# Attention with a looked-up feed-forward layer on eight cores: loads in another order with waits between them, one exponential a head, maxima turned by an fp32r matmul

## The chip, the cores and the metric

One Trainium2 chip, two dies of four cores. The program runs on all 8 cores at once; no core talks to another. The time is that of the slowest core in device microseconds, from several executions; one more execution is taken with a profile. A core has TensorE (PE; its weight loads are PEld), VectorE (DVE), ScalarE (ACT), GpSimd (POOL), and SyncE (SP), which here only issues transfers and waits.

## The reference

One pre-norm transformer layer on x of 4 x 512 x 1024, f32:

```python
x = x + attention(layernorm(x))      # 32 heads of 32, causal softmax, biases on q, k, v, out
x = x + ffn(layernorm(x))            # weights looked up in 16-entry tables from 4 bit planes
# attention: scores = q @ k.T / sqrt(32); att = softmax(where(causal, scores, -inf)); att @ v
# ffn: rows whose norm is above 64 would take 256-entry tables instead
```

A pair of cores shares a batch: each core has 256 query tokens (two tiles of 128) and all 512 key tokens (four tiles, its own two first).

## The kernel before

Every f32 product is made of three fp32r matmuls: an operand is split in a high part (ScalarE's copy, rounded to fp32r) and a low part (the rest, by VectorE or POOL), and high x high, high x low and low x high are summed in PSUM. All engines run programs written out by hand; each is strictly in order, and counting semaphores tie them together. What sets the order is thus the place of an instruction in its engine's program.

**Head.** SP issues the loads (lines 433 to 444): token tile 0, the mask rows, tile 1, weight chunk 0 (Q of head group 0), tiles 2 and 3, chunk 1 (K), biases, bit planes ("words") and tables. A chunk has 128 x 1024 words, 512 KB, and goes to one of two raw buffers; from the third on `load_w` waits until the low part of the chunk two before is split off. For each tile VectorE makes the statistics (`x_statistics`, line 859) as it lands, POOL the inverse deviation in six small steps (`rstd`, line 502), VectorE normalizes (`x_normalize`), TensorE turns the tile in eight transposes (`turn_x`, line 1159), ScalarE takes the high part from PSUM (`x_hi`) and VectorE the low part (`x_lows`). POOL also makes the low parts of the first two weight chunks (`split_lo`, line 368): that of chunk 0 ahead of the third tile's deviation, that of chunk 1 ahead of the fourth's. VectorE takes the third tile's statistics between the first two normalizations, and those of the fourth after the low parts of the first two tiles. TensorE's order (line 1182) is: turn tiles 0 and 1, Q of group 0 on its own two tiles (24 matmuls of 256 columns), turn tiles 2 and 3, K of group 0 (48 of 256), then the values of all heads from eight chunks (192 of 512 columns), and Q and K of group 1.

**Heads.** 32 slots follow, one for each head, with three beyond. `scores` makes a head's score rows with the causal mask added (by a bf16 matmul of the mask with an identity), VectorE takes their maxima, POOL writes the negative maxima as two columns of a 128 x 100 block, `fill` with kind "max" (line 1137) turns that block for the two query tiles by f32 transposes, ScalarE copies the turned maxima into the stack of q as further rows, and `scores_turned` (line 1103) makes the scores again with keys on partitions and the maxima subtracted. It computes four products of 256 query columns, in the order of key tiles 0, 2, 1, 3; of tiles 1 and 3 only the second 128 columns are ever used. ScalarE takes two exponentials of them (lines 709 and 710), one of 512 columns and one of the two used blocks of 128, into `probs`, 768 columns. `attend` multiplies with the values in plain f32. Between these, the slots carry the Q and K projections of the next groups, the splits of their weight chunks, and the table look-ups of the feed-forward weights, which VectorE, POOL and ScalarE share. `STEPS_SLOT` projection matmuls belong to one slot, half of them ahead of `scores_turned`.

**Tail.** Output projection, second normalization, feed-forward product, stores.

Of the kernel before, what the change touches and what calls it, by code (L numbers as in the profile page):

```python
# [18 lines left out]
KT = D // P  # L19
GH = P // HD  # L20
PROBS = 3
GROUPS = HEADS // GH
TILES = SEQ // P
OWN = 2
# [150 lines left out]
def build(nc, x, w_chunks, bias_cols, rows, bo, fbias, qweight, lut4, lut8, out):  # L175
    with ExitStack() as es:
        def sb(name, shape, dt=F32):
            return es.enter_context(nc.sbuf_tensor(name, shape, dt))
# [11 lines left out]
        xT_lo = sb("xT_lo", [P, KT, SEQ], F32R)  # L190
        ident = sb("ident", [P, P])
        identb = sb("identb", [P, P], BF16)
        mask_qk = sb("mask_qk", [P, P], BF16)
        mask_kq = sb("mask_kq", [P, P], BF16)
        bias = sb("bias", [P, 3, GROUPS])
# [202 lines left out]
        def _(sp):  # L398
# [31 lines left out]
                for n in range(RAW_LAST, F_CHUNK):  # L430
                    sp.dma_start(raw_chunk(n), w_chunks[n]).then_inc(w_last_loaded[n - RAW_LAST], 16)

            sp.dma_start(x_in[0], x[0:P, :]).then_inc(x_loaded[0], 16)

            sp.dma_start(probs[0][0:ROWS - ROW_MASK, :], rows).then_inc(rows_loaded, 16)
            for t in range(1, TILES):
                sp.dma_start(x_in[t], x[t * P:(t + 1) * P, :]).then_inc(x_loaded[t], 16)
                if t == 1:
                    load_w(0)
            load_w(1)  # L440
            sp.dma_start(bias[:, :, :], bias_cols).then_inc(small_loaded, 16)
            load_words(0)
            sp.dma_start(lut[:, :, :], lut4.rearrange("(o p) j -> p o j", p=P)).then_inc(lut_loaded, 16)
            load_words(1)
# [54 lines left out]
        def _(pool):  # L499
# [46 lines left out]
            pool.iota(shifts[:, 2, :], pattern=[[1, 32]], base=0, channel_multiplier=0).then_inc(tables_done, 1)  # L546
            pool.iota(ones, pattern=[[0, 32]], base=1, channel_multiplier=0).then_inc(tables_done, 1)
            for t in range(TILES):
                if t >= OWN:
                    split_lo(pool, t - OWN)  # L550
                pool.wait_ge(stats_done, t + 1)
                rstd(ln_mv[:, t:t + 1, 1], [ln_rs[:, i, t:t + 1] for i in range(4)])
            pool.tensor_copy(identb[:, :], ident[:, :]).then_inc(consts, 1)

            pool.affine_select(out=mask_qk[:, :], in_=mask_qk[:, :], compare_op=ALU.is_ge, fill=MASKED,
                               base=0, pattern=[[-1, P]], channel_multiplier=1).then_inc(consts, 1)
# [42 lines left out]
        def _(act):  # L599
# [77 lines left out]
            for s in range(SLOTS):  # L677
                if s < HEADS:
                    g, h = divmod(s, GH)

                    act.wait_ge(tr_fill, turned("max", s))
                    act.activation(stack_of[g % 2][ROW_MASK:ROWS, h, 0:QN], tr_ps[ROW_MASK:ROWS, 0:QN], ACT.Copy)\  # L682
                        .then_inc(tr_free, 1)
                for g, m in qk_parts_of_slot(s):
                    qk_hi_part(g, m)
                first, rest = [], []
                for o, j in leaves_of_slot(s):
                    if leaf_engine(o, j) == BY_SCALAR:
                        (rest if j < 4 else first).append((o, j))
                for o, j in first:  # L690
                    leaf(o, j)
                if s % 2 == 0 and 2 <= s <= HEADS:
                    pair = (s - 2) // 2
                    act.wait_ge(pv_done, pair + 1)
                    if pair >= 2:
                        act.wait_ge(tr_fill, turned("heads", pair - 2))
                    act.activation(pair_out[pair % 2][:, :], pv_ps[:, 0:QN], ACT.Copy)\
                        .then_inc(pv_copied, 1)
                for number, kind, index in fills_of_slot.get(s, []):
                    if kind == "group":  # L700
                        act.wait_ge(tr_fill, number + 1)
                        act.activation(attT_hi[:, index, :], tr_ps[:, 0:QN], ACT.Identity,
                                       bias=bias[:, V, index:index + 1]).then_inc(attT_hi_done, 1)
                if s < HEADS:
                    act.wait_ge(st_done, s + 1)
                    if s >= PROBS:

                        act.wait_ge(pv_done, (s - PROBS) // 2 + 1)
                    act.activation(probs[s % PROBS][:, 0:4 * P], st_ps[:, 0:512], ACT.Exp, scale=SCALE)  # L709
                    act.activation(probs[s % PROBS][:, 4 * P:6 * P].rearrange("p (k q) -> p k q", q=P),  # L710
                                   st_ps[:, 512:1024].rearrange("p (k q) -> p k q", q=QN)[:, :, P:QN],
                                   ACT.Exp, scale=SCALE).then_inc(exp_done, 1)
                for use in fills_of_slot.get(s, []):
                    if use[1] == "weights":
                        weights_turned(*use)
                for o, j in rest:
                    leaf(o, j)
                n = chunk_of_slot(s)
                if n is not None:
                    split_hi(n)  # L720
# [33 lines left out]
        def _(dve):  # L754
# [116 lines left out]
            x_statistics(0)  # L871
            x_statistics(1)
            x_normalize(0)
            x_statistics(2)
            x_normalize(1)
            x_lows(0)
            x_lows(1)
            x_statistics(3)
            x_normalize(2)
            x_normalize(3)  # L880
# [171 lines left out]
        def _(pe):  # L1052
# [29 lines left out]
            def scores(s):  # L1082
# [3 lines left out]
                    pe.wait_ge(stacked[h // 2], (g + 1) * 6 * 16)  # L1086
                if s == 0:
                    pe.wait_ge(rows_set, 2)
                    pe.wait_ge(consts, 7)

                    pe.wait_ge(v_copied, 4)
                else:

                    pe.wait_ge(max_done, s)
# [8 lines left out]
            def scores_turned(s):  # L1103

                g, h = divmod(s, GH)
                pe.wait_ge(tr_free, turned("max", s))
                if s:
                    pe.wait_ge(exp_done, s)
                qs, ks = stack_of[g % 2][:, h, 0:QN], stack_of[g % 2][:, h, QN:QN + SEQ]
                for place, tile in enumerate((0, 2, 1, 3)):  # L1110
                    pe.matmul(st_ps[:, place * QN:(place + 1) * QN], ks[:, tile * P:(tile + 1) * P], qs,  # L1111
                              start=(place % 2 == 0), stop=False)
                pe.matmul(st_ps[:, 0:P], identb[:, :], mask_kq[:, :], start=False, stop=True)
                pe.matmul(st_ps[:, 512 + P:512 + 2 * P], identb[:, :], mask_kq[:, :], start=False, stop=True)\  # L1114
                    .then_inc(st_done, 1)

            def attend(pair):
# [4 lines left out]
                pe.wait_ge(exp_done, 2 * pair + 2)  # L1122
                if pair:
                    pe.wait_ge(pv_copied, pair)
                for i, (tile, q0, at) in enumerate(((0, 0, 0), (2, 0, 2 * P), (1, P, 4 * P), (3, P, 5 * P))):
                    for place in range(2):
                        rows = slice(place * 2 * HD, place * 2 * HD + HD + 1)
                        mm = pe.matmul(pv_ps[rows, q0:QN], values[:, tile, 2 * pair + place, :],  # L1128
                                       probs[(2 * pair + place) % PROBS][:, at:at + QN - q0],
                                       start=(i == 0), stop=(i == 3))  # L1130
                mm.then_inc(pv_done, 1)

            def fill(number, kind, index):
# [3 lines left out]
                if kind == "max":  # L1137

                    pe.wait_ge(neg_max_done, index + 1)
                    for t in range(OWN):  # L1140
                        mm = pe.transpose(tr_ps[0:ROWS, t * P:(t + 1) * P], max_cols[index % 2][:, t, :].bitcast(F32),  # L1141
                                          ident[:, :])
                elif kind == "heads":
                    pe.wait_ge(pv_copied, index + 1)
                    for t in range(OWN):
# [230 lines left out]
```

## Time and profile before

| | |
|---|---|
| median of 3 runs | 329.18 us (327.51 to 329.98) |
| the profiled execution | 328.78 us, span 326.9 us (core 2) |
| spans of the eight cores | 322.0 to 326.9 us |
| busy on core 2, of its span | PE 83%, DVE 72%, ACT 51%, POOL 43% |
| TensorE weight loads (beside matmuls) | 64% |
| read from HBM | 21.59 MB, DMA queue of SP 36.7% of the DMA engines' time |

A busy share is a mean over stages with different limits, and matmul records overlap, so 83% is not TensorE at its peak. The stretches of the kernel have to be read one by one: rows by window show where an engine is the limit, rows in order of time show what each waits for, and the chain of waits shows what released the next step.

### The profile page before, as it was taken

The numbers are of one execution on the slowest core, as the hardware profiler recorded it, in microseconds if no ns is written. First come the engines' busy times: TensorE is split into PE (matmuls) and PEld (weight loads), VectorE is DVE, ScalarE is ACT, GpSimd is POOL, SyncE is SP. The second block draws the span as 40 slices with busy tenths as digits, with TensorE's granted clock in tenths as the row PEclk, the third lists the DMA queues.
The fourth block names the chain that finished last, engine by engine and source line by source line (L and its number), as shares of the span: only waits on it lengthen the run. The fifth ranks groups of instructions, "written<-read, shape, count | busy, mean of one in ns | idle before, by whom it ended". The sixth has DMA issues, their size and how long they took to land.

```text
span 326.9 us, 4466 instructions; the slowest of 8 cores (322.0 to 326.9 us)
## 1 busy us (share of the span) xinstructions
PE 270.6 (83%) x1593; PEld 210.1 (64%) x1593; DVE 233.9 (72%) x301; ACT 167.6 (51%) x249; POOL 140.0 (43%) x166
## 2 busy tenths in 40 slices
PE   0389999994978999998998799887787697759993
PEld 0379887873957777775876578664554375537872
DVE  1867979956997578976759578978968258777441
ACT  1225584364625686557656749388532735152610
POOL 3661552523426529164466354555628212048000
PEclk9999999999799999999799999999867879996998
DMA  7841574403416346055261550545786000000003
GB/s 184 228 128 29 155 173 118 135 25 109 74 64 144 130 104 178 0 134 150 56 159 60 121 162 8 139 128 117 174 191 245 0 0 1 2 0 0 2 28 106
DMA packets 16386, 32.42 MB, mean 99 GB/s; under 512 B 7652, under 2 KB 7652, under 8 KB 16360
## 3 DMA queue, kind: packets, MB, share of 16 engines
q1 hardware_dynamic: 16360, 32.08, 36.7%
q8 instruction: 15, 0.25, 0.4%
q14 instruction: 11, 0.09, 0.1%
HBM read 21.59 MB, written 1.05 MB: 69 GB/s over the span
## 4 chain that ended last, share of the span: by engine, by line
PE 30%; DVE 12%; POOL 10%; ACT 7%; issue 6%; SPq 2%; DMA 2%; DVEq 0%; POOLq 0%; ACTq 0%
PE score_ps L1215 5%; PE pv_ps L1128 5%; PE k_ps L1079 4%; POOL look L519 3%; POOL max_cols L532 3%; PE q_ps L1079 3%; PE st_ps L1111 3%; SPq L419 2%; POOL w_lo L375 2%; DVE look L802 2%; PE q_ps L1215 2%; ACT look L635 2%; DVE row_max L788 2%; DVE w_lo L375 2%; PE k_ps L1215 2%
## 5 line engine op out<-in xcount | busy, mean ns | idle before, releaser
L519 POOL TENSOR_SCALAR look<-low_bit,lut_diff,lut 128x1024 f32<-128x1024 f32 x30 | 49.0, 1637 | 59.1 <-DVE look L802 33.2
L532 POOL TENSOR_SCALAR max_cols<-row_max 128x2 fp32r<-128x2 f32 x32 | 28.1, 877 | 61.1 <-DVE row_max L788 61.1
L802 DVE COPY_PREDICATED look<-masks,look 128x1024 int32<-128x1024 uint16 x32 | 45.0, 1406 | 11.1 <-POOL look L519 9.5
L609 ACT ACTIVATE w_hi<-w_raw 128x1024 fp32r<-128x1024 f32 x29 | 30.6, 1060 | 22.0 <-DMA w_raw<-w_chunks 18.9
L802 DVE COPY_PREDICATED ffn_w<-masks,look 128x1024 int32<-128x1024 uint16 x24 | 38.1, 1587 | 0.6
L635 ACT ACTIVATE look<-low_bit,lut,lut_diff 128x1024 f32<-128x1024 f32 x22 | 27.2, 1238 | 5.3 <-DVE ffn_w L802 5.1
L815 DVE TENSOR_TENSOR masks<-words,places 128x1024 uint16<-128x1024 uint16 x32 | 29.2, 928 | 0.1
L787 DVE TENSOR_REDUCE row_max<-score_ps 128x1 f32<-128x256 f32 x32 | 13.4, 420 | 21.8 <-PE score_ps L1100 21.6
L1079 PE MATMUL k_ps<-xT_hi,w_hi 128*128 128x512 f32 (+1 forms) x72 | 28.8, 400 | 0.0
L709 ACT ACTIVATE probs<-st_ps 128x512 f32<-128x512 f32 x32 | 19.1, 598 | 18.6 <-PE st_ps L1114 17.8
L1079 PE MATMUL q_ps<-xT_hi,w_hi 128*128 128x256 f32 x64 | 22.4, 350 | 7.6 <-ACT values L671 4.5
L1128 PE MATMUL pv_ps<-probs,values 128*33 128x256 f32 (+1 forms) x256 | 27.6, 364 | 1.2 <-ACT probs L710 1.2
L375 POOL TENSOR_TENSOR w_lo<-w_raw,w_hi 128x1024 fp32r<-128x1024 f32 x10 | 24.8, 2476 | 8.7 <-ACT w_hi L609 8.7
L375 DVE TENSOR_TENSOR w_lo<-w_raw,w_hi 128x1024 fp32r<-128x1024 f32 x19 | 23.2, 1219 | 5.8 <-ACT w_hi L609 5.8
L1079 PE MATMUL k_ps<-xT_lo,w_hi 128*128 128x512 f32 (+1 forms) x72 | 26.6, 369 | 0.0
L1079 PE MATMUL k_ps<-xT_hi,w_lo 128*128 128x512 f32 (+1 forms) x72 | 26.6, 369 | 0.0
L1128 PEld LDWEIGHTS pv_ps<-probs,values 128*33 128x33 f32 x256 | 14.8, 122 | 13.5 <-issue 6.2
L1111 PE MATMUL st_ps<-stack 100*128 100x256 f32 x128 | 23.5, 307 | 0.0
L682 ACT ACTIVATE stack<-tr_ps 4x256 fp32r<-4x256 f32 x32 | 12.0, 377 | 22.1 <-PE tr_ps L1141 21.8
L788 DVE TENSOR_REDUCE row_max<-score_ps 128x1 f32<-128x512 f32 x32 | 21.8, 682 | 0.0
L1079 PEld LDWEIGHTS q_ps<-xT_hi,w_hi 128*128 128x128 f32 x64 | 14.3, 223 | 9.2 <-issue 7.4
L1079 PE MATMUL q_ps<-xT_lo,w_hi 128*128 128x256 f32 x64 | 20.0, 313 | 0.0
(196 smaller groups left out, 684.6 us busy)
## 6 DMA issues: line engine op xcount, KB each, us to landing
w_raw<-w_chunks SPq DMA_DIRECT2D x29, 512.0 KB, 4.8
stack<-qk_parts SPq DMA_DIRECT2D x96, 96.0 KB, 2.1
ffn_w<-x SPq DMA_DIRECT2D x4, 512.0 KB, 8.1
late<-w_chunks SPq DMA_DIRECT2D x3, 512.0 KB, 16.0
late<-x SPq DMA_DIRECT2D x2, 512.0 KB, 6.9
out<-values SPq DMA_DIRECT2D x4, 256.0 KB, 3.0
words<-qweight SPq DMA_DIRECT2D x8, 64.0 KB, 3.8
late<-bo SPq DMA_DIRECT2D x1, 512.0 KB, 10.2
```

The source lines that it names most:

```text
L375: eng.tensor_tensor(lo, raw, hi, ALU.subtract).then_inc(w_lo_done[by_vector(n)], 1)
L519: pool.tensor_scalar(look_buffer(o, LEAF_TO[j]).bitcast(F32), low_bit[:, :], lut_diff[:, o, j:j + 1], lut[:, o, 2 * j:2 * j + 1], ALU.mult ...
L532: pool.tensor_scalar(hi, row_max[par][:, :], -1.0, None, ALU.mult).then_inc(neg_max_hi, 1)
L609: act.activation(w_hi[n % RING][:, :], raw_chunk(n), ACT.Copy).then_inc(w_hi_done, 1)
L635: act.activation(look_buffer(o, LEAF_TO[j]).bitcast(F32), low_bit[:, :], ACT.Identity, bias=lut[:, o, 2 * j:2 * j + 1], scale=lut_diff[:, ...
L788: dve.tensor_reduce(row_max[par][:, 1:2], score_ps[:, 512:1024], AXIS.X, ALU.max).then_inc(max_done, 1)
L802: dve.copy_predicated(dst, masks[plane][:, :], src).then_inc(dq_done, 1)
L815: dve.tensor_tensor(masks[plane][:, :].rearrange("p (s h) -> p s h", s=SPAN), halves.unsqueeze(1).to_broadcast([P, SPAN, D // SPAN]), plac ...
L1079: return pe.matmul(proj_bank(n % 2)[:, t0:t1], w[:, kt * P:(kt + 1) * P], xt[:, kt, t0:t1], start=start, stop=(i == STEPS - 1 and t1 == (Q ...
L1111: pe.matmul(st_ps[:, place * QN:(place + 1) * QN], ks[:, tile * P:(tile + 1) * P], qs, start=(place % 2 == 0), stop=False)
L1128: mm = pe.matmul(pv_ps[rows, q0:QN], values[:, tile, 2 * pair + place, :], probs[(2 * pair + place) % PROBS][:, at:at + QN - q0], start=(i ...
L1215: mm = pe.matmul(banks[OUT_BANKS[2 * t + half]], a[:, kt, tokens], w[:, half * 512:(half + 1) * 512], start=(kt == 0 and part == 0), stop= ...
```

## The change

1. SP issues token tiles 0 and 1 at once, then waits: chunk 0 after tile 0 has landed, tile 2 and the biases after tile 1, tile 3 and the mask rows after chunk 0, chunk 1 after tile 2; the words and tables follow.
2. VectorE normalizes tile 1 straight after tile 0; the statistics of tile 2 go behind the low parts of tiles 0 and 1. POOL splits chunk 0 only after both normalizations, and chunk 1 only after all four.
3. `scores_turned` makes two products of 256 columns and two of 128, side by side, and one exponential covers all 768.
4. The maxima are turned by an fp32r matmul with an fp32r identity in place of an f32 transpose. POOL makes this identity by one more copy, and the first `scores` waits for it.

```diff
+PRODUCTS = ((0, 0, 0), (2, 0, 2 * P), (1, P, 4 * P), (3, P, 5 * P))
...
+            def load_x(t):
+                sp.dma_start(x_in[t], x[t * P:(t + 1) * P, :]).then_inc(x_loaded[t], 16)
+            load_x(0)
+            load_x(1)
+            sp.wait_ge(x_loaded[0], 16)
+            load_w(0)
+            sp.wait_ge(x_loaded[1], 16)
+            load_x(2)
+            sp.dma_start(bias[:, :, :], bias_cols).then_inc(small_loaded, 16)
+            sp.wait_ge(w_loaded[0], 16)
+            load_x(3)
             sp.dma_start(probs[0][0:ROWS - ROW_MASK, :], rows).then_inc(rows_loaded, 16)
-            for t in range(1, TILES):
-                sp.dma_start(x_in[t], x[t * P:(t + 1) * P, :]).then_inc(x_loaded[t], 16)
-                if t == 1:
-                    load_w(0)
+            sp.wait_ge(x_loaded[2], 16)
             load_w(1)
-            sp.dma_start(bias[:, :, :], bias_cols).then_inc(small_loaded, 16)
             load_words(0)
...
             for t in range(TILES):
-                if t >= OWN:
-                    split_lo(pool, t - OWN)
+                if t == OWN:
+                    pool.wait_ge(xn_done, OWN)
+                    split_lo(pool, 0)
                 pool.wait_ge(stats_done, t + 1)
                 rstd(ln_mv[:, t:t + 1, 1], [ln_rs[:, i, t:t + 1] for i in range(4)])
+            pool.wait_ge(xn_done, TILES)
+            split_lo(pool, 1)
             pool.tensor_copy(identb[:, :], ident[:, :]).then_inc(consts, 1)
+            pool.tensor_copy(identr[:, :], ident[:, :]).then_inc(consts, 1)
...
-                    act.activation(probs[s % PROBS][:, 0:4 * P], st_ps[:, 0:512], ACT.Exp, scale=SCALE)
-                    act.activation(probs[s % PROBS][:, 4 * P:6 * P].rearrange("p (k q) -> p k q", q=P),
-                                   st_ps[:, 512:1024].rearrange("p (k q) -> p k q", q=QN)[:, :, P:QN],
-                                   ACT.Exp, scale=SCALE).then_inc(exp_done, 1)
+                    act.activation(probs[s % PROBS][:, :], st_ps[:, 0:6 * P], ACT.Exp, scale=SCALE)\
+                        .then_inc(exp_done, 1)
...
             x_normalize(0)
-            x_statistics(2)
             x_normalize(1)
             x_lows(0)
             x_lows(1)
+            x_statistics(2)
             x_statistics(3)
...
-                for place, tile in enumerate((0, 2, 1, 3)):
-                    pe.matmul(st_ps[:, place * QN:(place + 1) * QN], ks[:, tile * P:(tile + 1) * P], qs,
-                              start=(place % 2 == 0), stop=False)
+                for tile, q0, at in PRODUCTS:
+                    pe.matmul(st_ps[:, at:at + QN - q0], ks[:, tile * P:(tile + 1) * P], qs[:, q0:QN],
+                              start=(at % 512 == 0), stop=False)
...
-                        mm = pe.transpose(tr_ps[0:ROWS, t * P:(t + 1) * P], max_cols[index % 2][:, t, :].bitcast(F32),
-                                          ident[:, :])
+                        mm = pe.matmul(tr_ps[0:ROWS, t * P:(t + 1) * P], max_cols[index % 2][:, t, :],
+                                       identr[:, :], start=True, stop=True)
```

## Rows read from the trace of the kernel before

**Rows 1.** Busy time by stretch: window, length, each engine, PEclk, DMA share, GB/s.

```profile
0.00:18.70 18.70, 3.91 (x16) 3.14 (x16) 9.66 (x16) 5.50 (x7) 9.09 (x31) 1.00 0.78 208
31.00:78.00 47.00, 45.73 (x196) 35.89 (x194) 38.75 (x35) 24.60 (x20) 17.53 (x9) 1.00 0.42 118
97.00:262.00 165.00, 144.57 (x1020) 109.12 (x1020) 120.50 (x174) 101.37 (x175) 85.25 (x89) 0.95 0.46 119
...
2.00:4.00 2.00, 0.00 (x0) 0.00 (x0) 0.00 (x0) 0.00 (x1) 0.22 (x3) 1.00 0.90 286
```

**Rows 2.** SP's queue in order of time: start, length, the transfer issued.

```profile
1.59 0.36 SPq L437 DMA_DIRECT2D ffn_w<-x  x1
```

**Rows 3.** VectorE in order of time, head of the kernel: start, length, line, operation.

```profile
4.02 1.29 DVE L760 BATCH_NORM_STATS2 ln_bn<-ffn_w 128x6 f32<-128x512 f32 x2 [4.02 <-DMA ffn_w<-x]
...
8.39 1.29 DVE L760 BATCH_NORM_STATS2 ln_bn<-ffn_w 128x6 f32<-128x512 f32 x2 [2.85 <-DMA ffn_w<-x]
...
9.84 0.76 DVE L766 TENSOR_SCALAR ffn_w<-ffn_w,ln_mv,ln_rs 128x1024 f32<-128x1024 f32 x1
...
13.32 1.94 DVE L766 TENSOR_SCALAR ffn_w<-ffn_w,ln_mv,ln_rs 128x1024 f32<-128x1024 f32 x1
...
18.56 1.27 DVE L760 BATCH_NORM_STATS2 ln_bn<-ffn_w 128x6 f32<-128x512 f32 x2
...
23.74 0.81 DVE L766 TENSOR_SCALAR ffn_w<-ffn_w,ln_mv,ln_rs 128x1024 f32<-128x1024 f32 x1 [1.86 <-POOL ln_rs L514]
```

**Rows 4.** POOL in order of time, head of the kernel.

```profile
7.41 0.19 POOL L514 TENSOR_TENSOR ln_rs<-ln_rs 128x1 f32<-128x1 f32 x1
...
12.38 2.34 POOL L375 TENSOR_TENSOR w_lo<-w_raw,w_hi 128x1024 fp32r<-128x1024 f32 x1
...
18.95 2.38 POOL L375 TENSOR_TENSOR w_lo<-w_raw,w_hi 128x1024 fp32r<-128x1024 f32 x1 [1.86 <-ACT w_hi L609]
21.41 0.54 POOL L509 TENSOR_SCALAR ln_rs<-ln_mv 128x1 f32<-128x1 f32 x1
...
23.51 0.19 POOL L514 TENSOR_TENSOR ln_rs<-ln_rs 128x1 f32<-128x1 f32 x1
```

**Rows 5.** TensorE in order of time, head and end of the value projection.

```profile
15.32 1.97 PE L1167 MATMUL st_ps<-ident,ffn_w 128*128 128x128 f32 x8 [2.63 <-DVE ffn_w L766]
18.70 0.58 PE L1079 MATMUL q_ps<-xT_hi,w_hi 128*128 128x256 f32 x1 [1.41 <-DVE xT_lo L772]
...
23.82 0.60 PE L1167 MATMUL pv_ps<-ident,ffn_w 128*128 128x128 f32 x4
...
25.49 0.36 PE L1079 MATMUL k_ps<-xT_hi,w_hi 128*128 128x256 f32 x1
...
31.24 0.63 PE L1176 MATMUL score_ps<-w_hi,xT_hi 128*128 128x512 f32 x2
...
81.78 0.55 PE L1079 MATMUL q_ps<-xT_hi,w_hi 128*128 128x256 f32 x1 [4.51 <-ACT values L671]
```

**Rows 6.** Chain of waits, 97 to 262 us: shares by line; single pieces.

```profile
by line: issue 10.5%; PE pv_ps L1128 8.8%; PE k_ps L1079 8.6%; POOL max_cols L532 5.2%; PE q_ps L1079 5.2%; PE st_ps L1111 5.0%; POOL look L519 4.5%; SPq L419 4.3%; POOL w_lo L375 4.2%; ACT look L635 3.9%; DVE row_max L788 3.5%; DMA w_raw<-
...
180.30 1.43 PE pv_ps L1128 x16
...
182.09 0.47 PE st_ps L1111 x4
182.57 0.07 PE st_ps L1113
182.64 0.06 PE st_ps L1114
...
191.16 0.22 PE tr_ps L1141 x2
```

**Rows 7.** ScalarE in order of time: the exponentials of one head.

```profile
98.98 0.60 ACT L709 ACTIVATE probs<-st_ps 128x512 f32<-128x512 f32 x1 [1.37 <-PE st_ps L1114]
99.47 0.38 ACT L710 ACTIVATE probs<-st_ps 128x256 f32<-128x256 f32 x1
```

More of the change, by code:

```diff
@@ L192, in build @@
         identb = sb("identb", [P, P], BF16)
+        identr = sb("identr", [P, P], F32R)
         mask_qk = sb("mask_qk", [P, P], BF16)
@@ L431, in load_late @@
                     sp.dma_start(raw_chunk(n), w_chunks[n]).then_inc(w_last_loaded[n - RAW_LAST], 16)
-            sp.dma_start(x_in[0], x[0:P, :]).then_inc(x_loaded[0], 16)
+            def load_x(t):
[9 more added lines that the diff above has]
+            load_x(3)
             sp.dma_start(probs[0][0:ROWS - ROW_MASK, :], rows).then_inc(rows_loaded, 16)
-            for t in range(1, TILES):
-                sp.dma_start(x_in[t], x[t * P:(t + 1) * P, :]).then_inc(x_loaded[t], 16)
-                if t == 1:
-                    load_w(0)
+            sp.wait_ge(x_loaded[2], 16)
             load_w(1)
-            sp.dma_start(bias[:, :, :], bias_cols).then_inc(small_loaded, 16)
             load_words(0)
@@ L1088, in scores @@
                     pe.wait_ge(rows_set, 2)
-                    pe.wait_ge(consts, 7)
+                    pe.wait_ge(consts, 8)
                     pe.wait_ge(v_copied, 4)
@@ L1109, in scores_turned @@
                 qs, ks = stack_of[g % 2][:, h, 0:QN], stack_of[g % 2][:, h, QN:QN + SEQ]
-                for place, tile in enumerate((0, 2, 1, 3)):
-                    pe.matmul(st_ps[:, place * QN:(place + 1) * QN], ks[:, tile * P:(tile + 1) * P], qs,
-                              start=(place % 2 == 0), stop=False)
+                for tile, q0, at in PRODUCTS:
+                    pe.matmul(st_ps[:, at:at + QN - q0], ks[:, tile * P:(tile + 1) * P], qs[:, q0:QN],
+                              start=(at % 512 == 0), stop=False)
                 pe.matmul(st_ps[:, 0:P], identb[:, :], mask_kq[:, :], start=False, stop=True)
-                pe.matmul(st_ps[:, 512 + P:512 + 2 * P], identb[:, :], mask_kq[:, :], start=False, stop=True)\
+                pe.matmul(st_ps[:, 512:512 + P], identb[:, :], mask_kq[:, :], start=False, stop=True)\
                     .then_inc(st_done, 1)
@@ L1124, in attend @@
                     pe.wait_ge(pv_copied, pair)
-                for i, (tile, q0, at) in enumerate(((0, 0, 0), (2, 0, 2 * P), (1, P, 4 * P), (3, P, 5 * P))):
+                for i, (tile, q0, at) in enumerate(PRODUCTS):
                     for place in range(2):
```

## The prediction

> **What bounds the kernel now.** I read the stages first [rows 1]. From 0 to 18.7 us TensorE is busy for 3.9 us only: the head waits for loads and for the normalization. From 31 to 78, the value projection, it is busy 45.7 of 47. From 97 to 262, where the 32 heads run, it is busy 144.6 of 165 us, and the chain of waits there [rows 6] is a mixture: the four TensorE lines that it names hold 27.6%, the rest is POOL, VectorE, ScalarE, queue time and loads. So no single engine bounds this stage, and a microsecond taken from TensorE is worth part of one. Then I read the head engine by engine in order of time [rows 2 to 5], as two of the five edits lie there.
>
> In the head the first token tile is there at 4.02, the second at 8.39, where VectorE had waited 2.85 us for it [rows 3]. The second load was issued at 1.59 [rows 2], so it took 6.8 us: it moved together with what stood behind it in the queue. Everything after it is serial: statistics 1.45 us (8.39 to 9.84), the second inverse deviation on POOL, the second normalization (13.32, slow at 1.94 us beside POOL's split, against 0.76 and 0.81 alone), turns (15.32), low parts, and the Q projection at 18.70 [rows 3, 5]. The K projection starts at 25.49, after the last turns, and the value projection follows it without a gap at 31.24 [rows 5].
>
> **Loads and order in the head.** The first two token tiles are now alone in the queue. A tile is 0.524 MB; at the 286 GB/s of 2 to 4 us [rows 1] that is 1.8 us, so the second would land at 5.9. The other end is 8.39, if what shared the memory was the other cores and not this queue. I take 6.5: at the head's mean of 208 GB/s [rows 1] a tile is 2.5 us, and the weight chunk that came between is now issued only after the first tile has landed. From there, by durations: statistics to 7.95 (POOL's first inverse deviation ends at 7.60 [rows 4], so the first normalization does not wait). POOL's second one takes 2.29 us (21.41 to 23.70 [rows 4]), to 10.25. The second normalization follows without a statistic in front of it, and at 0.76 us, because POOL's first split now waits for it: it ends at 11.0 against 15.26. From the end of that normalization to the Q projection were 3.44 us (15.26 to 18.70), so Q starts at 14.45; the split (2.34 us, 11.0 to 13.35) is done before. That is 4.25 us earlier.
>
> The order then gives most of it back. The third statistics now stand behind the low parts: 14.3 to 15.75, the fourth to 17.2. POOL's two inverse deviations end at 18.05 and 20.35, the last normalization (0.81) at 21.2, and only now POOL may split the second weight chunk: 2.38 us [rows 4], to 23.6. K cannot start before that: 23.65 against 25.49. Q, 24 matmuls in 5.12 us (18.70 to 23.82 [rows 5]), ends at 19.6, so it covers only part of this chain. Counted from the landing of the second tile, K starts 17.15 us later, against 17.10 before (8.39 to 25.49): **the head gains what that tile gains, 1.8 us**, between 0 (it lands at 8.39) and 2.2 (it lands at 5.9 and POOL's 7.60 binds).
>
> The other waits of SP's queue: the third tile waits for the second, the fourth and the mask rows for the weight chunk, the second chunk for the third tile, and words and tables stand behind all of these. Two transfers are in flight at any time; by 2 us each the third and fourth are there at about 10.5 and 12.5, before 14.3 and 15.75, and the second chunk at about 14.5, before its split at 21.2. Their cover is this normalization chain; without it each would cost its landing time. POOL's new copy of the identity is wanted by the first head only, like the masks behind it, after all of the value projection: nothing. VectorE's and ScalarE's table look-ups in the value projection start behind K's last part, and the one long wait after that stage (4.51 us, for ScalarE's copies [rows 5]) hangs on them, so it moves along with K. I pass 1.8 us to the end.
>
> **One exponential.** The pair runs from 98.98 to 99.85, 0.87 us [rows 7]. The two durations, 0.60 for 512 and 0.38 for 256 columns, make 0.86 ns a column, so 768 take 0.82. 0.05 us for each of 32 heads is 1.6 us of ScalarE, which is busy 101 of 165 [rows 1] and seldom the last: 0.3 us on the path, between 0 and 1.6.
>
> **Fewer turned scores, and the maxima.** A head had four products of 256 columns, 0.47 us or 0.1175 each; now two of them have 128. The two turns of the maxima, 128 columns through plain f32 transposes, take 0.22, 0.11 each [rows 6]; they become fp32r matmuls of 128. No row shows an fp32r matmul below 256 columns. Lower end: the bf16 mask product, also 128 x 128, is followed after 0.065 (0.07 and 0.06). Upper end: the plain f32 attend, 768 columns for each of two heads side by side in 1.43 us, 1.86 ns a column or 0.24 for 128. I take 0.11, as the turn has the same width and four-byte operands and weights. A head then saves 2 x 0.0075 = 0.015 us, 0.5 us over 32. What share of TensorE time is on the path: at least the 0.28 of the four lines, at most 144.6/165 = 0.88; I take 0.45, because turns stand in the chain as well without being named in that row. 0.2 us.
>
> Where the rows show 0.065 for the bf16 weights, the Trainium skill ("TensorE: Matmul & The Clock Gate", LDWEIGHTS) puts a weight load at columns/1.2 ns whatever the moving width, with a fast load that four-byte types do not get. By it, an estimate, a narrow product could not be spaced closer than 107 ns and a turn of 100 weight columns than 83; the saving would be 0.075 us a head, 1.1 us on the path in place of 0.2, and the time 326.0, inside the forecast's own range. It speaks against the lower end; no row here shows it.
>
> **Sum.** 1.8 + 0.3 + 0.2 = 2.3 us. The profiled execution took 328.78 (span 326.9, 1.9 around it), 0.4 under the median of 329.18; so 326.5 for it and **326.9** for the median. The bounds of the head, and cores that differ by 4.9 us in span from one another, make this case 325 to 329.
>
> **Rivals.**
> - Narrow fp32r products run at the bf16 mask's spacing. For it: nothing in the rows ties the spacing to the element size. Against: the f32 turn of the same width. A head saves 2 x 0.0525 + 2 x 0.045 = 0.195 us, 6.2 in all, 2.8 on the path (5.4 at the upper share): 324.3, at the least 321.7.
> - **Slower.** Below 256 columns an fp32r matmul runs at the plain f32 rate. Place: four matmuls a head, 128 in all. For it: every fp32r product of the kernel before has 256 or 512 columns, so no row excludes it, and the plain rate is there in the attend. Against: it would make the form depend on the width. Price: 2 x (0.24 - 0.1175) + 2 x (0.24 - 0.11) = 0.505 us a head, 16.2 in all, 7.3 on the path at 0.45. With the 2.1 of head and exponential that is 334.4; at 0.88 it is 341. It decides from a spacing s with 32 x 0.45 x (4s - 0.455) = 2.1: at 0.15 us the gain is gone, at 0.21 the kernel is 1% slower.
> - The loads were hidden anyway: the second tile lands at 8 us again, because all eight cores read in these microseconds; for it speaks that 0.78 of the DMA engines' time was taken at a mere 208 GB/s [rows 1], against it the 286 of 2 to 4 us. Then the order gives no more than it takes, and 0.5 us remain: 328.7. The same is reached if TensorE, idle for some 1.6 us ahead of K, starts K at the 1.2 GHz level at which Q ran (0.213 us for 256 columns, against 0.12 in K: 48 matmuls from 25.49 to 31.24 [rows 5]); granted clock reads 1.00 over that stretch.
>
> **Numbers.** About 1% is what a measurement can tell from no change. Chances: forecast 0.42, closer spacing 0.22, plain f32 rate 0.20, hidden loads 0.16. A gain over 1% means under 325.9: most of the second case (0.20), a third of the first (0.15), and 0.01: 0.36. Slower by over 1%, above 332.5: 0.19 of the third and 0.03 for disturbances of the first and last: 0.22. The rest, 0.42, is within 1%. The range runs from 322, the second case, to 334, which takes in the lower side of the third.
>
> **What would show it.** The second statistics' start (6.5 expected, 8.39 before), Q's start at 14.45 and K's at 23.65, with POOL's second split just before it; the third tile there before its statistics. One exponential of 0.82 us. The spacing of the 128-wide products: 0.11 expected, 0.065 or 0.24 in the rivals. If K starts later than 25 us or the spacing is above 0.15, the forecast is wrong.

## The result

The changed kernel took **326.89 us** in the median (before, beside it: 329.19), a ratio of **0.9941 with a 95% interval of 0.9921 to 0.9961**: 1.9 us, between 1.3 and 2.6. The profiled execution took 326.89 as well, its span is 325.1 us on core 1; the eight spans are 320.6 to 325.1. Executions in which some cores keep a lower clock throughout are left out of all ratios; of the kernel with the order only (below) just two were undisturbed, so its ratio on record, 1.0118 (1.0047 to 1.0189), isn't used, and the profile of the changed kernel taken again is read for its head alone.

The time is the forecast one, but it does not come from where the forecast put it. The stages, as in [rows 1], of the changed kernel's slowest core (window, length, busy time and instructions of each engine, PEclk, DMA share, GB/s):

```profile
0.00:18.70 18.70, 6.11 (x26) 5.33 (x27) 9.31 (x17) 5.79 (x7) 8.06 (x27) 1.00 0.68 187
31.00:78.00 47.00, 46.14 (x200) 36.36 (x198) 38.32 (x34) 24.44 (x19) 17.40 (x8) 1.00 0.38 111
97.00:262.00 165.00, 145.41 (x1031) 112.50 (x1032) 120.65 (x177) 100.24 (x145) 85.39 (x90) 0.95 0.45 119
```

TensorE does more in the first 18.7 us, 6.11 against 3.91, so Q does start earlier. VectorE in the head of that core, which answers to [rows 3] (start, length, line, operation, in brackets the idle time before it and its releaser):

```profile
6.00 1.29 DVE L772 BATCH_NORM_STATS2 ln_bn<-ffn_w 128x6 f32<-128x512 f32 x2 [6.00 <-DMA ffn_w<-x]
...
7.64 1.29 DVE L772 BATCH_NORM_STATS2 ln_bn<-ffn_w 128x6 f32<-128x512 f32 x2
...
9.62 0.81 DVE L778 TENSOR_SCALAR ffn_w<-ffn_w,ln_mv,ln_rs 128x1024 f32<-128x1024 f32 x1 [0.45 <-POOL ln_rs L523]
12.25 0.81 DVE L778 TENSOR_SCALAR ffn_w<-ffn_w,ln_mv,ln_rs 128x1024 f32<-128x1024 f32 x1 [1.82 <-POOL ln_rs L523]
...
16.36 1.28 DVE L772 BATCH_NORM_STATS2 ln_bn<-ffn_w 128x6 f32<-128x512 f32 x2
...
22.60 0.81 DVE L778 TENSOR_SCALAR ffn_w<-ffn_w,ln_mv,ln_rs 128x1024 f32<-128x1024 f32 x1 [1.82 <-POOL ln_rs L523]
```

The second tile no longer makes VectorE wait: its statistics follow the first ones at 7.64 without a gap. But the first ones start at 6.00, 2 us later than the 4.02 of [rows 3]. Then POOL is the last: 0.45 and 1.82 us of idle time are put down to its deviations. Core 0 of the same execution, same view:

```profile
4.19 1.28 DVE L772 BATCH_NORM_STATS2 ln_bn<-ffn_w 128x6 f32<-128x512 f32 x2 [4.19 <-DMA ffn_w<-x]
...
6.86 1.29 DVE L772 BATCH_NORM_STATS2 ln_bn<-ffn_w 128x6 f32<-128x512 f32 x2 [1.14 <-DMA ffn_w<-x]
...
10.93 0.81 DVE L778 TENSOR_SCALAR ffn_w<-ffn_w,ln_mv,ln_rs 128x1024 f32<-128x1024 f32 x1 [1.86 <-POOL ln_rs L523]
```

Here the first tile came at 4.19, as before, and the second at 6.86. All eight cores fall into these two kinds. Cores 0, 2, 5 and 7 begin at 4.19 to 4.58 and start K at 24.2 to 24.9; cores 1, 3, 4 and 6 begin at 6.00 to 6.41 and start K at 25.7 to 26.1. Before, K started at 24.7 to 25.7 on all of them. The four cores with the late first tile are also the four longest of this execution (323.4 to 325.1 us, against 320.6 to 321.5), and the time is that of the longest.

POOL and TensorE on core 1, for [rows 4] and [rows 5]:

```profile
7.62 0.23 POOL L518 TENSOR_SCALAR ln_rs<-ln_mv 128x1 f32<-128x1 f32 x1 [5.41 <-DVE ln_mv L775]
...
9.67 0.80 POOL L518 TENSOR_SCALAR ln_rs<-ln_mv 128x1 f32<-128x1 f32 x1
...
23.50 2.37 POOL L377 TENSOR_TENSOR w_lo<-w_raw,w_hi 128x1024 fp32r<-128x1024 f32 x1 [0.93 <-DVE ffn_w L778]
```

```profile
16.50 0.58 PE L1091 MATMUL q_ps<-xT_hi,w_hi 128*128 128x256 f32 x1 [1.41 <-DVE xT_lo L784]
...
25.92 0.39 PE L1091 MATMUL k_ps<-xT_hi,w_hi 128*128 128x256 f32 x1 [1.36 <-POOL w_lo L377]
```

K's last releaser is POOL's second split, which waited for the last normalization, as forecast; Q starts 2.2 us earlier than in [rows 5] and K 0.4 later. Over the eight cores the means are: second statistics 8.02 to 7.30, Q 18.34 to 15.91, K 25.3 to 25.2, first exponential 98.78 to 98.64 (an expectation below has 98.78 for the changed kernel by a slip). The other profiles agree: K's mean is 25.0 to 25.5 in the five with the head of before and 25.2 to 25.3 in the three with the new one.

Behind the first exponential there is the gain. From the first to the last of the 32 exponentials the eight cores took 157.6 us in the mean before, and 155.8 after. The one exponential, and the pieces of the chain of waits for the four turned products and the two turned maxima, against 0.60 and 0.38 in [rows 7] and 0.47 and 0.22 in [rows 6]:

```profile
99.28 0.81 ACT L723 ACTIVATE probs<-st_ps 128x768 f32<-128x768 f32 x1 [1.36 <-PE st_ps L1126]
```

```profile
106.18 0.18 PE tr_ps L1153 x2
...
109.82 0.41 PE st_ps L1123 x4
```

The two pieces are 0.06 and 0.04 us shorter. But they go by the ends of matmuls, which the profile models; what TensorE gains is read from the start of what follows. The four products and the mask product behind them, before (core 2) and changed (core 1); the changed ones are shown once more from later points on, so that the third and the fourth have rows of their own:

```profile
181.85 0.72 PE L1111 MATMUL st_ps<-stack 100*128 100x256 f32 x4
182.41 0.23 PE L1113 MATMUL st_ps<-mask_kq,identb 128*128 128x128 bf16 x1
```

```profile
109.57 0.66 PE L1123 MATMUL st_ps<-stack 100*128 100x256 f32 x4
...
109.89 0.34 PE L1123 MATMUL st_ps<-stack 100*128 100x128 f32 x2
...
109.95 0.28 PE L1123 MATMUL st_ps<-stack 100*128 100x128 f32 x1
110.07 0.23 PE L1125 MATMUL st_ps<-mask_kq,identb 128*128 128x128 bf16 x1
```

From the first product to the mask product are 0.56 us before and 0.50 now: **a head saves 0.06 us of TensorE, 2.0 us over 32 heads**. The two narrow products are not alike. The first is followed after 0.06 us, the second, with the mask product behind it, after 0.12; the expectations below have 0.0875 for each, from the chain. The 0.04 us of the maxima is not TensorE's time, as the experiment on them shows.

### The profile page after: what moved, and what is told of

It reads as the page before. It is cut to its first block, busy times and chain, and to the rows that moved or that the text cites. A ratio compares the mean times of both kernels' runs of the same rounds, so it can differ in the third digit from the quotient of the medians.

```text
span 325.1 us, 4437 instructions; the slowest of 8 cores (320.6 to 325.1 us)
## 1 busy us (share of the span) xinstructions
PE 270.4 (83%) x1593; PEld 212.2 (65%) x1593; DVE 232.1 (71%) x301; ACT 165.8 (51%) x217; POOL 140.4 (43%) x167
## 4 chain that ended last, share of the span: by engine, by line
PE 35%; DVE 13%; POOL 9%; ACT 7%; issue 6%; DVEq 0%; POOLq 0%
PE k_ps L1091 6%; PE pv_ps L1140 6%; PE score_ps L1227 5%; PE st_ps L1123 3%; PE q_ps L1091 3%; POOL look L528 3%; DVE look L814 3%; PE q_ps L1227 2%; PE tr_ps L1168 2%; DVE row_max L800 2%; PE k_ps L1227 2%; POOL max_cols L541 2%; ACT look L649 2%; DVE w_lo L377 2%; POOL w_lo L377 1%
## 5 line engine op out<-in xcount | busy, mean ns | idle before, releaser
L723 ACT ACTIVATE probs<-st_ps 128x768 f32<-128x768 f32 x32 | 26.0, 812 | 19.0 <-PE st_ps L1126 18.6
L1140 PE MATMUL pv_ps<-probs,values 128*33 128x256 f32 (+1 forms) x256 | 28.4, 373 | 1.1 <-ACT probs L723 1.1
L377 DVE TENSOR_TENSOR w_lo<-w_raw,w_hi 128x1024 fp32r<-128x1024 f32 x19 | 23.9, 1256 | 5.5 <-ACT w_hi L623 5.5
L1123 PE MATMUL st_ps<-stack 100*128 100x128 f32 (+1 forms) x128 | 22.4, 300 | 0.0
L1091 PE MATMUL q_ps<-xT_hi,w_lo 128*128 128x256 f32 x64 | 20.3, 317 | 0.0
```

The source lines that it names most:

```text
L377: eng.tensor_tensor(lo, raw, hi, ALU.subtract).then_inc(w_lo_done[by_vector(n)], 1)
L1091: return pe.matmul(proj_bank(n % 2)[:, t0:t1], w[:, kt * P:(kt + 1) * P], xt[:, kt, t0:t1], start=start, stop=(i == STEPS - 1 and t1 == (Q ...
L1123: pe.matmul(st_ps[:, at:at + QN - q0], ks[:, tile * P:(tile + 1) * P], qs[:, q0:QN], start=(at % 512 == 0), stop=False)
```

## The experiments

The theory after the result: the head gives nothing by the time the heads begin, as the first tile comes late on one core of each pair and the order gives Q's gain back; the slots' TensorE work is the gain. The rival: my terms hold, the head gives 1.8 us and something in the slots hides it.

In the table, "slots" is the length from the start of the first head's exponential to the start of the last head's, in the mean of the eight cores. A part of it is lost to TensorE's clock, and differs from execution to execution. "Work" is that length less the sum of (1 - granted clock) x length over its 4 us windows. It is an estimate, as not all of a low stretch is on the path, and stands on one execution each: the three kernels with the slots of before have 151.4 to 151.9, the six with all edits of the slots 149.5 to 150.1.

| kernel | ratio (95%) | K start | first exponential | slots | work |
|---|---|---|---|---|---|
| before | 1 | 25.3 | 98.8 | 157.6 | 151.4 |
| changed | 0.9941 (0.9921 to 0.9961) | 25.2 | 98.6 | 155.8 | 150.1 |
| head only | 0.997 (0.994 to 1.0) | 25.3 | 98.7 | 155.9 | 151.9 |
| loads only | 0.999 (0.9959 to 1.002) | 25.0 | 98.4 | 156.3 | 151.6 |
| narrow products | 0.9957 (0.9926 to 0.9988) | 25.5 | 98.9 | 155.2 | 150.3 |
| and one exponential | 0.9946 (0.9917 to 0.9976) | 25.1 | 98.6 | 155.0 | 150.8 |
| maxima only | 1.0002 (0.9971 to 1.0033) | 25.2 | 98.7 | 158.3 | 151.2 |
| all of the slots | 0.9964 (0.9939 to 0.9989) | 25.0 | 98.4 | 155.8 | 150.0 |
| changed, first tile alone | 0.9953 (0.9924 to 0.9981) | 26.1 | 99.7 | 155.5 | 149.5 |
| changed, again | 0.9921 (0.9887 to 0.9955) | 25.2 | - | - | - |
| changed, no waits | 0.9931 (0.9903 to 0.9959) | 25.1 | 98.5 | 156.2 | 150.0 |
| third statistics earlier | 0.9902 (0.9867 to 0.9937) | 23.8 | 97.2 | 155.2 | 149.5 |
| and early split | 0.9895 (0.986 to 0.9929) | 24.0 | 97.4 | 155.4 | 149.7 |

**Head only.** The kernel before with the load and order parts of the diff.

> The kernel before with the new loads, their waits and the new order of VectorE and POOL; the slots are untouched. Theory A (the head gives back on the order and on the first tile what the second tile gains, as the mean first exponential at 98.79 us before and 98.78 after suggests): ratio 1.000, within 0.998 to 1.002, the Q projection some 2.5 us earlier on average and K within 0.4 us of before. Theory B (the prediction's own term: the head gains 1.8 us and passes it to the end, and some loss in the slots hides it): ratio 0.9945.

0.997 (0.994 to 1.0), an interval that holds the figures of both. K's mean is 25.3 and the first exponential 98.7: nothing has been gained when the heads begin, so theory B's path, 1.8 us by way of K, is not there, and the work of the slots is no less than before. Yet something is gained: the mean span of the eight cores, over the executions counted, is 323.2 us against 324.3 before (10 and 35 executions, standard error of the difference 0.2). Where this gain, by the ratio 1.0 us (0 to 2.0), comes from stays open; see the last section.

**Narrow products, two exponentials.** `for tile, q0, at in PRODUCTS` in `scores_turned`, and the pair of exponentials over the packed 768 columns.

> The kernel before with two of each head's four turned products narrowed to 128 columns; the exponential stays a pair, of 512 and 256 columns. Theory A (the narrow products are spaced 0.0875 us, as the chain's 0.41 us for four against 0.47 before suggests, 2.1 us of TensorE over 32 heads, and ScalarE's pair is hidden): most of the change's gain, ratio 0.995 to 0.997. Theory B (the prediction's terms: narrow products worth 0.2 us, exponential 0.3): ratio 0.9994.

0.9957 (0.9926 to 0.9988), 1.4 us (0.4 to 2.4). The 0.9994 of my terms is outside. The chain of waits has the shorter piece here, too:

```profile
103.21 0.41 PE st_ps L1111 x4
```

**And one exponential.** The edit, shortened:

```
-  act.activation(probs[:, 0:4 * P], st_ps[:, 0:4 * P], Exp); act.activation(probs[:, 4 * P:], ...)
+  act.activation(probs[:, :], st_ps[:, 0:6 * P], Exp)
```

> As the kernel with narrowed products, and one exponential of 768 columns a head in place of the pair. Theory A (the gain is TensorE's): within 0.001 of the kernel with the pair, 0.994 to 0.997. Theory B (the gain of the stage is ScalarE's, which stands between a head's products and its attend): 0.9945 here, and 0.998 to 1.000 with the pair.

0.9946 (0.9917 to 0.9976), 0.0011 or 0.4 us below the kernel with the pair, where the intervals are 0.003 to each side; the work is not less (150.8 against 150.3). Theory B wanted no gain with the pair, and there it was 1.4 us: the gain is TensorE's. What the single exponential adds is too small to be told.

**Maxima only.** `pe.transpose(..., ident)` becomes `pe.matmul(..., max_cols, identr)`, with POOL's copy.

> The kernel before with the maxima turned by a matmul in the four-byte short form instead of a plain transpose; nothing else. Theory A (the pair of turns holds TensorE as long as before, 0.11 us each, while its weight load goes from 0.125 to 0.165 us): ratio 1.000, within 0.999 to 1.002. Theory B (the turn is faster by the same 0.0225 us as a narrow product, and the chain's 0.36 to 0.39 against 0.42 us is that gain): 32 x 0.045 = 1.4 us of TensorE, ratio 0.9965 to 0.998.

1.0002 (0.9971 to 1.0033): by time theory A. The chain of waits looks like theory B, 0.18 for the pair as in the whole change, against 0.22:

```profile
105.61 0.18 PE tr_ps L1143 x2
```

The starts tell whose time that is. The mask product ahead of the two turns, the turns, the third projection matmul behind them, and ScalarE's copy of the turned maxima; before (core 2), then here (core 5):

```profile
105.64 0.22 PE L1100 MATMUL score_ps<-mask_qk,identb 128*128 128x128 bf16 x1
105.69 0.38 PE L1141 MATMUL tr_ps<-ident,max_cols 128*100 128x128 f32 x2
...
106.38 0.40 PE L1079 MATMUL k_ps<-xT_hi,w_lo 128*128 128x512 f32 x1
...
106.11 0.38 ACT L682 ACTIVATE stack<-tr_ps 4x256 fp32r<-4x256 f32 x1 [0.79 <-PE tr_ps L1141]
```

```profile
105.39 0.22 PE L1102 MATMUL score_ps<-mask_qk,identb 128*128 128x128 bf16 x1
105.41 0.37 PE L1143 MATMUL tr_ps<-identr,max_cols 128*100 128x128 f32 x2
...
106.14 0.40 PE L1081 MATMUL k_ps<-xT_hi,w_lo 128*128 128x512 f32 x1
...
105.82 0.38 ACT L684 ACTIVATE stack<-tr_ps 4x256 fp32r<-4x256 f32 x1 [0.74 <-PE tr_ps L1143]
```

From the mask product to that projection are 0.74 us before and 0.75 here, to ScalarE's copy 0.47 and 0.43. So the turned maxima are ready 0.04 us sooner, and TensorE goes on no sooner: theory A. One thing more differs: over the executions counted the mean granted clock is 0.949 here and 0.953 before, by estimate up to 1.5 us of a span. Why it is lower is open.

**Loads only.** The new loads, VectorE and POOL in their old order.

> The kernel before with the new loads and their waits alone; VectorE and POOL keep their order. Theory A (the second tile does land earlier, and it is the new order that gives it back): the second statistics start by 7.5 us on average instead of 8.4, K starts 0.8 to 1.5 us earlier than the 25.3 us of before, and the first exponential with it; ratio 0.996 to 0.998. Theory B (the shared start of two tiles and the later third tile give nothing, whatever the order): K within 0.4 us of 25.3, ratio 0.999 to 1.001.

0.999 (0.9959 to 1.002). The second statistics start at 7.28 in the mean, as theory A had it, but K gains only 0.3 us: theory B. The reason is the late first tile again. K starts at 24.0 to 24.4 on the four cores with an early first tile and at 25.2 to 26.5 on the others. Core 0, one of the late:

```profile
12.86 1.29 DVE L767 BATCH_NORM_STATS2 ln_bn<-ffn_w 128x6 f32<-128x512 f32 x2 [2.32 <-DMA ffn_w<-x]
...
14.30 0.86 DVE L773 TENSOR_SCALAR ffn_w<-ffn_w,ln_mv,ln_rs 128x1024 f32<-128x1024 f32 x1
```

In the old order the third tile's statistics stand ahead of the second normalization, and the third tile, now held back by a wait, makes VectorE idle for 2.32 us. The load edit without the order edit moves the wait from the second tile to the third.

**Order only.** The old loads, VectorE and POOL in the new order.

> The kernel before with the new order of VectorE and POOL alone; the loads are the old ones. Theory A (the order starts Q earlier and lets K wait for the last normalizations and POOL's second split): Q 1.5 to 2.5 us earlier than 18.3, K between unchanged and 1 us later than 25.3, ratio 1.000 to 1.003. Theory B (what the changed head gains, a ratio of 0.997 with loads and order together, is the order's): K earlier, ratio 0.996 to 0.998.

Its times decide nothing. In the profiled execution Q starts at 16.2 in the mean, 2.2 us earlier, and K at 25.4, 0.1 later: theory A's picture of the order, seen in one execution.

**All of the slots**, with the head of before.

> All the edits of the slots (narrow products, one exponential, maxima by the short form) with the head of before. Theory A (the head gives nothing): ratio 0.9935 to 0.995, that of the whole change. Theory B (the head gives a third to a half of the whole): ratio 0.996 to 0.997.

0.9964 (0.9939 to 0.9989), 1.2 us; the interval holds both theories' figures.

**Changed, first tile alone.** `sp.wait_ge(x_loaded[0], 16)` stands ahead of `load_x(1)`.

> The changed kernel, in which the second token tile is issued only when the first has landed, together with the first weight chunk. Theory A (the two tiles issued together delay the first one, to 6.0 us and more on half of the cores): the first statistics start by 4.3 us on every core, the second by 7.0 to 7.5, and K on the cores that were late (25.7 to 26.1 us) comes 0.5 to 1 us earlier; ratio to before 0.991 to 0.993. Theory B (K hangs on the order alone, third and fourth statistics behind the low parts and POOL's split behind them, whatever the first tile does): K within 0.3 us of the changed kernel's 25.2, ratio 0.994.

The first statistics are at 4.0 to 5.0 on all cores, as A had it, and the rest missed: the second tile comes at 7.2 to 7.4 on four cores and at 9.3 to 9.7 on the other four, and K there at 27.0 to 27.3. Core 1, VectorE and TensorE:

```profile
9.68 1.29 DVE L771 BATCH_NORM_STATS2 ln_bn<-ffn_w 128x6 f32<-128x512 f32 x2 [3.17 <-DMA ffn_w<-x]
```

```profile
27.15 0.39 PE L1090 MATMUL k_ps<-xT_hi,w_hi 128*128 128x256 f32 x1 [1.34 <-POOL w_lo L377]
```

In the mean over the cores the second statistics start 1.1 us later than in the changed kernel and K 0.9 later. So the second tile's landing does count, and theory B is wrong too; by time, 0.9953, the kernel can't be told from the changed one. On the late cores the second tile does not move slowly, it starts late. Core 1, with the DMA share and GB/s at the end of the row, has its first tile at 4.98 us, and then nothing moves for 2 us:

```profile
5.00:6.00 1.00, 0.00 (x0) 0.00 (x0) 1.00 (x2) 0.00 (x0) 0.00 (x0) 1.00 0.00 0
6.00:7.00 1.00, 0.00 (x0) 0.00 (x0) 0.48 (x2) 0.00 (x0) 0.32 (x2) 1.00 0.00 0
7.00:8.00 1.00, 0.00 (x0) 0.00 (x0) 0.00 (x0) 0.00 (x0) 0.84 (x3) 1.00 0.89 254
```

Core 0 has its first tile at 3.98 and moves 283 GB/s from 5 to 6 us.

**Changed, again; and three heads that differ from it.** These four ran together.

> The changed kernel once more, on the same chip as the three below, so that they can be held against it. Theory A (the head gives the slowest core little or nothing): 0.993 to 0.996, as the slots alone (0.9964) within the intervals. Theory B (the head is worth the 1 us that loads and order together showed): 0.992 to 0.994.

0.9921 (0.9887 to 0.9955), in theory B's range and just below theory A's; the interval holds figures of both and overlaps with the slots alone.

No waits: the four `sp.wait_ge` between the loads are out, the order stays.

> The changed kernel with the loads in the same order of need and the queue's four waits between them taken out. Theory A (the order in the queue is what brings the second tile early, the waits only leave gaps of 140 to 150 GB/s): the first statistics within 0.3 us of the changed kernel's on both kinds of core (4.2 to 4.6 and 6.0 to 6.4 us), the second likewise, K within 0.4 us of 25.2, ratio 0.993 to 0.995. Theory B (the waits keep what stands behind from sharing the memory with the second tile): second statistics back at 8 us, K 1 us later, ratio 0.996 to 0.998.

Theory A: first statistics at 4.2 to 4.5 and 5.4 to 6.0, second as in the changed kernel, K 25.1, 0.9931. From 5 to 10 us of core 0 (an early core in the changed kernel, a late one here), changed and then without waits:

```profile
5.00:10.00 5.00, 0.79 (x4) 0.82 (x5) 2.86 (x6) 1.06 (x1) 2.92 (x9) 1.00 0.69 202
```

```profile
5.00:10.00 5.00, 0.00 (x0) 0.00 (x0) 3.61 (x7) 0.82 (x1) 2.10 (x7) 1.00 0.95 288
```

The waits lower what the queue moves from 288 to 202 GB/s (over the eight cores from 241 to 288 down to 173 to 209) and bring nothing earlier; the order in the queue is what brings the second tile.

Third statistics earlier: `x_statistics(2)` moves ahead of `x_lows(0)`.

> The changed kernel with the third token tile's statistics put ahead of the low parts, into VectorE's wait for the turns. Theory A (K hangs on the chain statistics, POOL's deviations, last normalization, POOL's split, which began 1.6 us too late because VectorE did the low parts first): Q up to 0.8 us later, K 0.8 to 1.6 us earlier than the changed kernel's mean of 25.2 us, first exponential with it; ratio to before 0.989 to 0.992. Theory B (POOL binds, as its first split and two deviations of 2.3 us each stand in series whenever VectorE is ready): K within 0.5 us of 25.2, ratio 0.993 to 0.995.

Theory A. K starts at 23.8 in the mean, 1.4 us earlier, and the first exponential at 97.2. Core 0 (a late one), VectorE and POOL:

```profile
12.97 1.28 DVE L772 BATCH_NORM_STATS2 ln_bn<-ffn_w 128x6 f32<-128x512 f32 x2
```

```profile
21.73 2.37 POOL L377 TENSOR_TENSOR w_lo<-w_raw,w_hi 128x1024 fp32r<-128x1024 f32 x1 [0.93 <-DVE ffn_w L778]
```

The statistics that core 1 of the changed kernel made at 16.36 are now done in the wait for the turns, and the second split starts at 21.73 instead of 23.50. The ratio is 0.9902 (0.9867 to 0.9937), 0.0019 or 0.6 us below the changed kernel beside it, with overlapping intervals; that K and the first exponential are 1.4 us earlier is plain in the rows. The mean span of the eight cores, over the executions counted, is 320.6 us against 321.4 (5 and 9 executions, standard error of the difference 0.2): in that mean some 0.8 of the 1.4 us reach the end.

And early split: `pool.wait_ge(xn_done, TILES)` ahead of the second split is out as well.

> As the kernel with the third statistics moved, and POOL's split of the second weight chunk follows its last inverse deviation at once, without waiting for the last normalization. Theory A (that wait costs K the normalization and leaves the split behind it): K a further 0.7 to 1.2 us earlier, ratio 0.986 to 0.990. Theory B (the normalization slows beside the split, 1.9 us in place of 0.8, and K waits for the turns behind it): K within 0.4 us of the kernel with the wait.

Theory B: K at 24.0, and 0.9895 (0.986 to 0.9929), no different from the kernel with the wait. Core 0, VectorE, POOL:

```profile
20.85 2.84 DVE L777 TENSOR_SCALAR ffn_w<-ffn_w,ln_mv,ln_rs 128x1024 f32<-128x1024 f32 x1 [1.87 <-POOL ln_rs L523]
```

```profile
20.76 2.38 POOL L377 TENSOR_TENSOR w_lo<-w_raw,w_hi 128x1024 fp32r<-128x1024 f32 x1
```

The normalization starts 0.09 us after the split and ends 0.55 after it: 2.84 us, where alone it takes 0.81. One gains a microsecond, the other loses two. The Trainium skill ("SBUF — State Buffer", SBUF: two separate sides) says that GpSimd and a VectorE operation in a two-port mode take the shared pair of ports as an exclusive lock for a whole instruction, so that the second one blocks. The rows agree in part: 2.29 of the 2.84 us lie beside the split, but what is left, 0.55, is less than the 0.81 of a normalization alone, so either some of it was done beside the split or the split's recorded end is late.

## Why the time came out right, and which steps did not

- **The time**: 326.9 forecast, 326.89 measured. This is luck, two errors of opposite sign. The head was to give 1.8 us and gives 0.1 at K, with 1.0 (0 to 2.0) in its time by a way not found; the slots were to give 0.5 and gave 1.2 (0.4 to 2.0). These two times alone would exclude neither term; K's start and the starts behind the products do.
- **Loads and order: wrong, 1.8 us forecast, 0.1 at K in the mean.** Two inputs failed. I left the first tile at 4.02, and with two tiles issued together it came at 6.00 to 6.41 on one core of each pair. And I took the second tile's 8.39 from [rows 3], the slowest core alone; before, it lay between 7.35 and 8.61 over the eight cores, so the mean gain was 0.7 us and not 1.9. On late cores the first deviation of POOL, forecast to be done at 7.60, ran from 7.62 to 9.6 and took VectorE's place as the last. On core 0 the working holds within some 0.7 us: second statistics 6.86 (6.5 forecast), second normalization 10.93 (10.25), Q 15.18 (14.45), K 24.32 (23.65). Half of the shift there is the tile's landing; POOL's second deviation adds to it, as its first step took 0.67 us beside VectorE's normalization, where the first deviation's took 0.23.
- **The order gives Q's gain back: right.** From Q to K were 6.8 us before [rows 5], 9.4 after, with POOL's second split just before K.
- **The waits**: costed at nothing, and the kernel without them can't be told from the one with them (0.9931, and 0.9921 beside it).
- **One exponential**: the duration is right, 0.81 us for the forecast 0.82. Its worth, 0.3 us forecast, is not shown: 0.4 us by the ratios, in an interval that also holds 0, and none in the work.
- **Narrow products and maxima: the term mis-sized**, 0.2 us forecast. I took 0.11 us for both, from the plain transpose of the same width, which saves 0.015 a head. TensorE saved 0.06, all of it by the products; the turned maxima saved it nothing. The 2.0 us over 32 heads make 0.9 at my share of 0.45, and the products alone measured 1.4 (0.4 to 2.4), so the size was off and the share is left open. One narrow product is followed after 0.06 us, as the first rival had it, the other after 0.12. The slower rival (0.24 below 256 columns) is excluded by the same rows.
- **The weight load.** The Trainium skill ("TensorE: Matmul & The Clock Gate", LDWEIGHTS) has columns/1.2 ns, so 107 for 128 columns and 83 for 100. The trace of the changed kernel agrees: the two loads of a turn (100 columns) start 0.085 us apart, those of the four products (128 columns) 0.11 to 0.12. Before, the turns' loads, of plain f32, started 0.044 to 0.048 apart, closer than the rule, and there the measurement decides. So my estimate missed on both edits: it gave the two narrow products 0.02 us a head, and they saved 0.06; it gave the turns 0.05, and they saved TensorE nothing.
- **Hidden loads**, the third rival: its time (328.7) did not come, but K gained as little as it said, and for another reason than the one given, as the second tile did land earlier. The other way to that figure, K at the lower clock level, is excluded: K's matmuls follow each other after 0.12 us, as before.

## What to carry to other kernels

Read a load's landing on every core before you cost it: a transfer that is late on the profiled core can be early on its neighbour, and a new order of loads can move both. When a wait in front of a serial chain is shortened, look for idle time of the engine that runs the chain and put the chain's next step into it; here one moved statistic gave 1.4 us at K, which no load order did. Read what a narrower matmul saves from the start of what follows it: the rate of another operation of the same width did not tell it, and the chain's pieces showed a gain for the turned maxima that TensorE did not have.

## What the runs showed of the hardware

**Pairs of cores.** In seven profiles with both first tiles issued together, one core of each pair (0 and 1, 2 and 3, 4 and 5, 6 and 7) began its statistics at 4.1 to 4.6 us and the other at 5.1 to 6.4, and which one changed from profile to profile. Before, with a single tile ahead, they were 0.4 to 0.9 us apart, and the core with the later first tile had the earlier second one (7.97 against 8.61 on cores 0 and 1). In the changed kernel the early core's first tile is there 1.5 to 2.1 us before the late one's, yet its second tile (6.6 to 7.2) lands behind the late one's first (6.0 to 6.4). The Trainium skill ("HBM Reference", Specifications) says that the two cores of a pair share the bandwidth of one memory. No run here shows that this is the cause: the profile does not tell when the two cores start relative to each other, and with the first tile alone the late core waited 2 us in which nothing of its own moved. What goes with it, in all 14 profiles and each of the four pairs, is the start of the program in the core's own record: 12 to 13 us into it on the late core, 62 us to 8 ms on the other.

**The same pause, another clock.** The kernel before, core 2, and the kernel with the head only, core 2, at the change from one head group to the next (columns as in [rows 1]):

```profile
152.00:156.00 4.00, 2.29 (x18) 1.89 (x17) 2.26 (x4) 3.95 (x5) 1.36 (x2) 1.00 0.36 118
156.00:160.00 4.00, 4.00 (x24) 3.61 (x22) 3.96 (x7) 2.40 (x5) 2.06 (x1) 0.59 0.00 2
```

```profile
152.00:156.00 4.00, 2.30 (x21) 2.05 (x19) 3.06 (x6) 3.95 (x6) 1.36 (x2) 1.00 0.00 0
156.00:160.00 4.00, 4.00 (x39) 3.07 (x39) 4.00 (x6) 2.89 (x6) 2.35 (x2) 1.00 0.04 10
```

TensorE is busy for 2.29 and 2.30 us of the first four. Behind it the granted clock falls to 0.59 in the one, mostly the 1.2 GHz level, and stays at 1.00 in the other: 24 matmuls against 39 in the next 4 us. Between 156 and 160 us the clock fell on six of eight cores before, on two with the head only and on five in the changed kernel. By the sum used in the table a core's slots lose 6.2 us to the clock in the mean before, 4.1 with the head only, and 5.8 in the changed kernel. This may be the 1.0 us that the head alone showed: in that one profile the slots are 1.7 us shorter with no less work. But it is one execution of each, and the mean clock over the executions counted is 0.953 and 0.954, some 0.2 us of a span, so whether a shift of the head moves these stretches for good or by chance stays open.
